# Storing fields one chunk further ahead, and spreading the first layer's rows from SBUF to SBUF

### Which function is being tuned?

```python
e = jnp.stack([tbl_0[ids[:, 0]], ..., tbl_39[ids[:, 39]]], axis=1)          # (512, 40, 32)
h0 = relu(einsum('bid,bjd,ijs->bsd', e, e, W0) + b0[None, :, None])          # s = 128
next_hidden, direct0 = h0[:, :64, :], h0[:, 64:, :]
direct1 = relu(einsum('bid,bjd,ijs->bsd', e, next_hidden, W1) + b1[None, :, None])
z = sum(concatenate([direct0, direct1], axis=1), axis=-1)
h = relu(concatenate([z, dense_ctx], axis=1) @ W_top1 + b_top1)
h = relu(h @ W_top2 + b_top2)
y = h @ W_top3
```

### What does the change do?

The gathered rows of a chunk are stored five chunks ahead of its layer 1 instead of four, behind the layer-0 loads instead of before them; the gathers run six ahead instead of five, with one more chunk of gathers and one more store ahead of the loop. The scratch `hidden`, its store and its load are gone: four DMAs read the hidden rows of `hd` in SBUF, each takes every fourth row and writes it to eight partitions of h1. What reuses `hd` waits for those four.

```diff
-        def store_hidden(cit, q):
-            sp.wait_ge(hd_done, 2 * cit + (q + 1))
-            sp.dma_start(scratch(hidden, cit, q, HALF), hd[0:HALF, q, :]).then_inc(h_stored[q], 16)
-        def load_hidden(cit, q):
+        def spread_hidden(cit, q):
             ...
                 sp.wait_ge(mul_done, count("product", cit - 1, (q * STEPS + XA - 1, "S")))
-            sp.wait_ge(h_stored[q], 16 * (cit + 1))
-            sp.dma_start(h1[:, q, :, :].rearrange("p b n -> p (b n)"),
-                         scratch(hidden, cit, q, HALF).rearrange("(v b) n -> v (b n)", b=HB)
-                         .unsqueeze(1).broadcast_to([HV, XU, HB * COLS])).then_inc(h_loaded[q], 16)
+            sp.wait_ge(hd_done, 2 * cit + (q + 1))
+            for b in range(HB):
+                sp.dma_start(h1[:, q, b, :], hd[b:HALF:HB, q, :].unsqueeze(1).broadcast_to([HV, XU, COLS])
+                             ).then_inc(h_loaded[q], 16)
 ...
         def finish_layer0(cit, q, unit):
-            need(act, h_stored[q], 16 * cit)
+            need(act, h_loaded[q], 16 * HB * cit)
 ...
         def pool_body(it):
-                if r == GATHER_AT[0] and exists(it, c + 5):
-                    take_indices(*half(it, c + 5))
+                if r == GATHER_AT[0] and exists(it, c + 6):
+                    take_indices(*half(it, c + 6))
                 ...
-                            fetch_rows((c + 5) % 2, g)
+                            fetch_rows((c + 6) % 2, g)
 ...
         def sync_body(it):
             for c in range(2):
                 if exists(it, c + 1):
                     load_x1(*half(it, c + 1))
-                    load_hidden(*half(it, c + 1))
-                if exists(it, c + 4):
-                    store_fields(*half(it, c + 4))
-                if exists(it, c + 2):
-                    store_hidden(*half(it, c + 2))
+                    spread_hidden(*half(it, c + 1))
                 if exists(it, c + 4):
                     load_layer0(*half(it, c + 4))
+                if exists(it, c + 5):
+                    store_fields(*half(it, c + 5))
 ...
             store_fields(1, 0)
-            store_hidden(0, 0)
             load_layer0(1, 0)
             load_x1(0, 0)
-            load_hidden(0, 0)
+            spread_hidden(0, 0)
             store_fields(1, 1)
-            store_hidden(0, 1)
             load_layer0(1, 1)
+            store_fields(2, 0)
 ...
-            for cit, q in ((0, 0), (0, 1), (1, 0), (1, 1), (2, 0)):
+            for cit, q in ((0, 0), (0, 1), (1, 0), (1, 1), (2, 0), (2, 1)):
                 take_indices(cit, q)
```

More of the change, by code:

```diff
@@ L169, in build @@
     fields = nc.dram_tensor("fields", [CHUNKS * EXT, COLS], f32, kind="Internal").ap()
-    hidden = nc.dram_tensor("hidden", [CHUNKS * HALF, COLS], f32, kind="Internal").ap()
     ctx = ExitStack()
@@ L227, in build @@
         x1_loaded, s0_loaded, r0_loaded = sems("x1_loaded"), sems("s0_loaded"), sems("r0_loaded")
-        h_stored, h_loaded = sems("h_stored"), sems("h_loaded")
+        h_loaded = sems("h_loaded")
         w0_loaded, w1_loaded, bias_loaded, top_loaded = (
@@ L334, in multiply @@
                 if s["layer"] == 1:
-                    dve.wait_ge(h_loaded[q], 16 * (cit + 1))
+                    dve.wait_ge(h_loaded[q], 16 * HB * (cit + 1))
                 else:
@@ L489, in load_x1 @@
                          .unsqueeze(0).broadcast_to([HV, XU, XA * COLS])).then_inc(x1_loaded[q], 16)
-        def store_hidden(cit, q):
-            sp = nc.sync
-            sp.wait_ge(hd_done, 2 * cit + (q + 1))
-            sp.dma_start(scratch(hidden, cit, q, HALF), hd[0:HALF, q, :]).then_inc(h_stored[q], 16)
-        def load_hidden(cit, q):
+        def spread_hidden(cit, q):
             sp = nc.sync
@@ L551, in pool_body @@
                 c, r = divmod(k, STEPS)
-                if r == GATHER_AT[0] and exists(it, c + 5):
-                    take_indices(*half(it, c + 5))
+                if r == GATHER_AT[0] and exists(it, c + 6):
+                    take_indices(*half(it, c + 6))
                 if any(m == "P" for m, _, _ in units_of(it, k)):
                     low_by_pool(it, k)
-                if exists(it, c + 5):
+                if exists(it, c + 6):
                     for g, at in enumerate(GATHER_AT):
                         if at == r:
-                            fetch_rows((c + 5) % 2, g)
+                            fetch_rows((c + 6) % 2, g)
         def tensor_body(it):
```

### Where does the old version spend its time?

How to read it: one execution, slowest core, us unless ns; L and a number is a source line. 1 busy time by engine, 2 the same in 40 slices (tenths; PEclk the granted TensorE clock), 3 DMA queues, 4 the chain that set the end, 5 groups by cost and what they waited for, 6 DMA issues and landing times.

```text
span 797.2 us, 8424 instructions
## 1 busy us (share of the span) xinstructions
PE 717.8 (90%) x2276; PEld 419.3 (53%) x2276; DVE 606.5 (76%) x421; ACT 415.7 (52%) x548; POOL 603.3 (76%) x383
## 2 busy tenths in 40 slices
PE   0468899999999999999999999999999999999998
PEld 0124455655555555555555555555555555565564
DVE  1248578798878788977888889877878799787970
ACT  0214455555555556556555565556555565565542
POOL 5526678978888798888988888888878978666650
PEclk9979899999999999999999999999999999999999
DMA  5688778887888889877878888888878998789500
GB/s 134 168 199 179 177 171 189 193 189 176 182 178 187 168 187 200 187 170 182 184 185 171 188 202 195 180 180 177 188 168 192 189 200 181 182 174 214 119 0 1
DMA packets 66909, 137.21 MB, mean 172 GB/s; under 512 B 41215, under 2 KB 44543, under 8 KB 54735
## 3 DMA queue, kind: packets, MB, share of 16 engines
q1 hardware_dynamic: 61360, 132.25, 74.8%
q0 software_dynamic: 5120, 2.63, 1.9%
q10 hardware_dynamic: 414, 2.17, 0.9%
HBM read 128.63 MB, written 8.39 MB: 172 GB/s over the span
## 4 chain that ended last, share of the span: by engine, by line
DMA 65%; SPq 21%; PE 7%; issue 3%; DVE 2%; POOL 1%; ACT 0%; DVEq 0%; ACTq 0%
DMA fields<-rows 59%; SPq L474 10%; SPq L479 5%; DMA h<-hidden 4%; PE acc L442 3%; SPq L458 2%; SPq L488 2%; SPq L502 2%; DVE z L367 1%; PE acc L723 1%; PE acc L447 1%; DMA r<-fields 1%; PE acc L448 1%; PE acc L449 1%; DMA idx_base<-idx_base_dram 1%
## 5 line engine op out<-in xcount | busy, mean ns | idle before, releaser
L398 POOL TENSOR_TENSOR zl<-z,zh 128x1024 fp32r<-128x1024 f32 x186 | 442.7, 2389 | 111.0 <-ACT zh L310 109.9
L367 DVE TENSOR_TENSOR z<-xr,h 128x2048 f32<-128x2048 f32 (+1 forms) x160 | 297.0, 1858 | 125.7 <-DMA h<-hidden 92.7
L442 PE MATMUL acc<-z,raw 128*128 128x512 f32 (+1 forms) x728 | 352.1, 605 | 41.6 <-DVE z L367 41.5
L310 ACT ACTIVATE zh<-z 128x1024 fp32r<-128x1024 f32 x186 | 196.5, 1056 | 247.4 <-DVE z L367 241.0
L447 PE MATMUL acc<-zh,w1h 128*128 128x512 f32 x384 | 194.7, 507 | 32.3 <-POOL zl L398 32.0
L442 PEld LDWEIGHTS acc<-z,raw 128*128 128x128 f32 (+1 forms) x728 | 139.8, 193 | 150.2 <-issue 132.1
L410 POOL DMA_INDIRECT rows<-table_dram,idx_slot x160 | 155.4, 971 | 31.9 <-issue 22.0
L448 PE MATMUL acc<-zh,w1l 128*128 128x512 f32 x384 | 151.9, 396 | 0.0
L449 PE MATMUL acc<-zl,w1h 128*128 128x512 f32 x384 | 151.5, 395 | 0.0
L367 DVE TENSOR_TENSOR z<-xr,r 120x2048 f32<-120x2048 f32 x64 | 126.2, 2014 | 31.4 <-DMA r<-fields 31.4
L447 PEld LDWEIGHTS acc<-zh,w1h 128*128 128x128 f32 x384 | 72.0, 188 | 119.0 <-POOL zl L398 84.1
(11 more groups left out here) (36 smaller groups left out, 175.3 us busy)
## 6 DMA issues: line engine op xcount, KB each, us to landing
x<-fields SPq DMA_DIRECT2D x32, 1280.0 KB, 13.3
h<-hidden SPq DMA_DIRECT2D x32, 1024.0 KB, 17.4
r<-fields SPq DMA_DIRECT2D x32, 768.0 KB
s<-fields SPq DMA_DIRECT2D x64, 192.0 KB
r<-fields SPq DMA_DIRECT2D x32, 192.0 KB
hidden<-hd SPq DMA_DIRECT2D x32, 128.0 KB, 16.2
s<-fields SPq DMA_DIRECT2D x64, 48.0 KB
rows<-table_dram,idx_slot POOLq DMA_INDIRECT x160, 8.9
```

The lines of the kernel that those rows point to most:

```text
L310: act.activation(zh[0:p, at, :, :], source, ACT.Copy).then_inc(high_done, 1)
L367: dve.tensor_tensor(to, x, other, ALU.mult).then_inc(mul_done, 1)
L398: pool.tensor_tensor(zl[0:p, at, :, :], z[0:p, z_slot(k, first):z_slot(k, first) + 2, :], zh[0:p, at, :, :].bitcast(f32), ALU.subtract).th ...
L442: mm = pe.matmul(acc, raw[:, place * S0:(place + 1) * S0], z[0:p, z_slot(k, b), :], start=start, stop=stop)
```

### How long did it take before?

| | |
|---|---|
| median of three runs | 797.99 us |
| the profiled execution, its own time | 799.06 us |
| its span | 797.2 us |
| TensorE busy | 717.8 us (90%) |
| VectorE busy | 606.5 us (76%) |
| GpSimd busy | 603.3 us (76%) |
| ScalarE busy | 415.7 us (52%) |
| the queue of SyncE's transfers, share of 16 DMA engines | 74.8% |
| chain that ended last: `fields<-rows` | 59% of the span |
| chain that ended last: SyncE's queue | 21% of the span |
| SyncE's queue waiting at L469 for `fields<-rows` | 235.7 us, 29 times |
| one x1 load: size, us to landing | 1280 KB, 13.3 |
| one h load: size, us to landing | 1024 KB, 17.4 |

### What happened to the run time?

The kernel now needs 6.8% less time.

The changed kernel takes 744.97 us (median of four runs, 744.15 to 745.41) against 799.42 us for the kernel before, run beside it: a ratio of 0.9316, with a 95% interval of 0.9289 to 0.9344.

The account below looks back on a forecast made before the run. The prediction took SyncE's instruction stream, with the field store's landing in it, as the bound, and TensorE as next. Terms of -32 (turns), -4 (last h load) and +5 us (start) gave about -31, 767 us, between 750 and 788.

Parts of the forecast that it names:

- What bounds the kernel: Between about 110 and 710 us: SyncE's instruction stream with the store's 16.5 us landing, 22.52 us a chunk; then TensorE, 20.75 us.
- The gain of a turn: Main loop: each turn falls from 22.5 to an estimated 21.3 us, with four resources close and short buffers; -32 us in all.
- The number of turns: Main loop: about 27 turns get the shorter time, the multiplier in the -32 us term.
- The wait for an h load near the end: Near the end VectorE waits for the last h load, which should come earlier: -4 us.
- The start: Before its first subtraction GpSimd must make five more gathers and wait for a further store: +5 us.
- The way to the other side: h rows as 512 packets of 2 KB might take twice as long: DMA engines need 22.8 us a turn, about 810 us.

### Why the kernel became faster, and why by more than predicted

**The main cause.** Before, SyncE issued the store of a chunk's gathered rows behind six layer-0 loads (1440 KB) and two large loads (x1, 1280 KB, and h, 1024 KB) and then had to see it landed before it could go on: 16.5 us of landing and 6 us of issuing made a turn of 22.5 us per chunk, while TensorE needs 20.64. Taking that landing out of the order, or making it short, is the whole gain. It is shown by one edit to the old kernel: with the store merely issued ahead of the x1 and h loads, still four chunks ahead and with the hidden rows still going through DRAM, it landed within 2.9 us of its issue in the turn shown, SyncE never waited for it between 200 and 600 us, and the kernel took 743.3 us, a ratio of 0.934 to the kernel before, against 744.97 us and 0.9316 for the whole change.

The prediction put the long landing down to x1 and h. The layer-0 loads ahead of these have a part in it: x1 landed 13.2 us after its issue behind them, and 8.6 in the kernel with the store first, where only that stood ahead of it in its turn (medians).

The Trainium skill, in "DMA: Bandwidth & Descriptors", section "Rules for kernel authors", advises to issue a DMA early, compute, and wait on its semaphore late. The traces agree: with the store issued a turn earlier SyncE's wait for it fell from 235.7 us to 45.8.

**What bounds the kernel: right.** The prediction named SyncE's order with the store's landing in it, and TensorE as what takes over. After, TensorE was busy for 400.00 of 400 us.

**The gain of a turn: mis-sized, and this is the step that failed.** The prediction's main term was 27 turns that each fall from 22.5 to 21.3 us, -32. For TensorE alone it had worked out 20.75 us from the matmuls' starts, and to that it added an allowance for four resources close to their limits with short buffers. The trace shows 20.64: no allowance was due. Over the 27 turns between the ends of the second and the 29th chunk the kernel before took 22.73 us a turn and the kernel after 20.64, together -56.3. Of the 24 us by which the term was short, 27 x (21.3 - 20.64), or 18, are the allowance, and 6 are the turn before, which was read off one turn of 22.52.

That no allowance was due was close. Without one of the three matmuls of each split tile, 3.7 us of TensorE's work in a turn, a full turn still took 20.38 us, and the chain was GpSimd's. So the next limit lies only 0.26 us below TensorE's, and that was enough to keep TensorE fed. The prediction put GpSimd at 19.2 us, which is its busy time; with the gaps between its instructions it needs 20.38.

**The number of turns: right.** The two turns at the end gained nothing: 15.08 and 13.59 us before, 15.07 and 13.57 after.

**The wait for an h load near the end: came, but smaller.** The prediction gave -4 us. VectorE waited 4.3 us for that load before, until 727 us, and no longer after; the turn with that wait went from 25.3 to 23.0 us, -2.3.

**The start: right.** Five more gathers and one more store ahead of GpSimd's first subtraction were put at +5 us. That subtraction started 6.7 us later, the first chunk ended 3.8 us later and the second 4.7. Issuing the store first, without the extra chunk of lead, avoids this: there the first chunk ended at 87.4 us, and before at 87.5.

**The way to the other side: did not come.** Had the 2 KB rows from SBUF to SBUF taken the DMA engines twice as long, 22.8 us a turn by the prediction, the kernel would have slowed. After, the engines were busy for 0.87 of a turn of 20.64 us, 18.0 us, against 18.5 before. The four loads of h from SBUF alone (the spread) made the kernel faster, 769.53 us, and so did four loads of 2 KB rows from DRAM in their place, 770.12 us.

**What the parts are worth.** They do not add up: the store moved alone gives a ratio of 0.9415 (0.9368 to 0.9462), the spread from SBUF alone 0.9659, both 0.9316 (0.9289 to 0.9344). Both act on one link. The spread shortens the store's landing from 16.5 to 13.2 us at the price of 2.4 us of issuing, but with the landing out of the chain there is nothing left for it to shorten: in the middle of both kernels the turns alternate between 20.72 and 20.56 us. The store alone took 748.71 us and both 744.97, in separate sessions, where the kernel before itself differed by 4 us. By the ratios, whose intervals do not meet, part of that is real; in the traces 2.1 of the 2.4 us between the spans lie ahead of the first chunk's end (93.4 us against 91.3). What makes the start shorter was not tested. A theory that the trip through DRAM was a limit by itself falls: with it in place the kernel took 743.3 us. VectorE's 92.7 us of waiting for h was a symptom, since the h load too was issued only when the store had landed: with the store alone moved, VectorE did not wait for h between 200 and 600 us.

**What stays open.** Why four DMAs of 2 KB rows let the store behind them land sooner than one of 8 KB rows. They are issued over 2.6 us in place of 0.5, so the loads ahead have longer to drain, but that alone is paid for in issuing. The rest, 0.9 us a turn (22.52 to 21.59), could come from the size of the rows or from how the DMAs' rows are interleaved. Neither was tried alone.

### What carries over to other kernels?

When one queue issues stores and the loads that depend on them, look for a store placed behind large loads and waited for in the same turn: here its landing took 16.5 us behind 3.7 MB of loads, and 2.9 with none of them ahead. Move it ahead of the loads, or a turn earlier, before touching how many bytes move; the cheaper of the two, a change of order, gave the same here. When the new bound is worked out from the starts of an engine's instructions, forecast that bound itself: here the next engine needed only 0.26 us less and TensorE was not slowed. And read an engine's need from the distance between its turns where you can: GpSimd's busy time, 19.2 us a turn, hid a need of 20.38.

### What did the runs show of the hardware?

One 1 MB load of 8 KB rows was worse for this queue than four of 2 KB rows: 797.1 us against 770.12, same source, same bytes. The store behind it landed 16.0 us after its issue with the one load and 13.5 with the four (medians of its 80 KB part). With the landing out of the chain it made no difference to a turn: 20.64 us with one load from DRAM and with four from SBUF. The Trainium skill, in "DMA: Bandwidth & Descriptors", section "Rules for kernel authors", recommends at least 1 MiB per DMA for the most bandwidth. These runs measured the kernel's time and not the bandwidth of a DMA by itself; by the time, DMAs of a quarter of that size were better while a store behind them was waited for.

Issuing a DMA is not always short. The store of the hidden rows, eleventh in a row behind the six layer-0 loads, x1, h and the two field stores, kept SyncE for 6.3 to 9.7 us before; with the store of fields moved, the same instruction took 0.49 us as a median. The rows for `hidden<-hd`, between 200 and 600 us, of the kernel before and of the one with only the store moved (ns min/median/max, first and last start):

```profile
L494 SPq DMA_DIRECT2D hidden<-hd x18: 6309/7789/9739, 212.1 to 599.3; - x18
```

```profile
L494 SPq DMA_DIRECT2D hidden<-hd x20: 489/494/3241, 207.3 to 599.3; - x20
```

Before, it ran beside the landing that SyncE had to wait for anyway (it ended at 426.0 us, the landing at 433.6), so it cost nothing.
